# Turning the attention output for the output product by transposing DMAs

## What was changed

The text output is split into high and low fp16 parts in SBUF (the high one by ScalarE, the low one by GpSimd), and one transposing DMA from the sync queue turns both (1280 columns). The image weights are split likewise and laid out as high, low, high in 240 of 256 columns; a second transposing DMA turns them. The matching rows of the image values are copied once into a table of the same packing, so that the three products of the image weights become two. TensorE's six transposes per tile and the two operations that emptied them from PSUM are gone. In the sync queue's loop both transposing DMAs, with their waits, stand ahead of the residual's load and of the stacking of the next tile's queries.

```diff
@@ -170,7 +170,11 @@
         rT = part(P, 2, 2, P, dt=F16)
         stats = part(P, 2, HEADS, W_G)
         text = part(P, HEADS, D)
-        oT = part(P, 2, CC + 1, P, dt=F16)
+        o_hl = part(P, 2 * CC * P + 2 * P, dt=F16)
+        oT = part(P, 2 * CC + 2, P, dt=F16)
+        wv_rows = part(P, 2, B, C, dt=F16)
         x_res = part(P, 2, C)
         y = part(P, 2, C)
         s_max = part(P, 2, HG + 2)
@@ -191,7 +195,7 @@
         ip_sum = part(P, HEADS)
         ip_inv = part(P, HEADS)
         ip_w = part(P, HEADS)
-        p_ip = part(P, P)
+        p_ip = part(P, NHN)
@@ -199,6 +203,9 @@
         (R_CTX, R_WK, R_WKI, R_WV, R_WVI, R_WQ, R_WO, KF, KIF, VF, AF, GF, G2F, WQF, WOF, C1, C2,
          RHO, WVF, YM, GSC, R_WVJ, SCR0, SCR1, SCR2, N_WVJ) = range(26)
         (N_CTX, N_WK, N_WKI, N_WV, N_WVI, N_WQ, N_WO, M0) = range(8)
+        TXT = CC * P
+        PIP = 2 * TXT
         def F(k):
             return fac[:, k:k + 1]
@@ -238,8 +245,9 @@
         ip_kept_ready, ip_ready = sem("ip_kept_ready"), sem("ip_ready")
         diff_ready, eip_ready, ipw_ready, pip_ready, pip_zero = (
             sem(n) for n in ("diff_ready", "eip_ready", "ipw_ready", "pip_ready", "pip_zero"))
-        oT_psum, oT_hi, oT_lo, y_psum, res_ready = (
-            sem(n) for n in ("oT_psum", "oT_hi", "oT_lo", "y_psum", "res_ready"))
+        text_hi, text_lo, pip_hi, pip_lo, oT_go, ld_text, ld_pip, ld_wv, y_psum, res_ready = (
+            sem(n) for n in ("text_hi", "text_lo", "pip_hi", "pip_lo", "oT_go", "ld_text", "ld_pip", "ld_wv",
+                             "y_psum", "res_ready"))
         y_ready = [sem("y_ready_0"), sem("y_ready_1")]
         block = stack.enter_context(nc.Block())
@@ -378,14 +386,36 @@
                             sp.dma_start(q_stack[32 * k:32 * k + 32, u, j, :],
                                          q_hl[32 * j:32 * j + 32, hl, :]).then_inc(ld_qs[u], 16)
+            def transpose_text(n):
+                sp.wait_ge(text_lo, n + 1)
+                sp.sem_inc(oT_go, 1)
+                if not before(n, 1):
+                    sp.wait_ge(y_psum, 2 * n)
+                    sp.sem_inc(oT_go, 1)
+                sp.dma_start_transpose(oT[:, 0:2 * CC], o_hl[:, 0:PIP]).then_inc(ld_text, 16)
+            def transpose_pip(n):
+                sp.wait_ge(pip_lo, n + 1)
+                sp.sem_inc(oT_go, 1)
+                sp.dma_start_transpose(oT[:, 2 * CC:], o_hl[:, PIP:]).then_inc(ld_pip, 16)
             inputs_read(sp)
             stack_queries(0, 0)
             stack_queries(1, 1)
             prepared(sp)
+            for rows, half, at, part_of in ((NHN, 0, 0, HI), (P - NHN, 0, NHN, HI), (2 * NHN - P, 1, 0, HI),
+                                            (96, 1, 2 * NHN - P, LO)):
+                first = P - NHN if (half, at) == (1, 0) else 0
+                sp.dma_start(wv_rows[at:at + rows, half], wv_hl[first:first + rows, part_of]).then_inc(ld_wv, 16)
             for n, u, _b, _f in tiles(sp):
                 if loads_ahead(n):
                     sp.wait_ge(xhat_ready, n + 1)
                     load_x(n + 2, u)
+                if not before(n, 2):
+                    transpose_text(n - 2)
+                    transpose_pip(n - 2)
                 if not before(n, 1):
                     if not before(n, 3):
                         residual_added(sp, n - 2)
@@ -395,8 +425,12 @@
                 if not before(n, 2):
                     residual_added(sp, n - 1)
                     sp.dma_start(out_t[n - 2], y[:, u, :]).then_inc(st_y[u], 16)
+            transpose_text(NT - 2)
+            transpose_pip(NT - 2)
             residual_added(sp, NT - 2)
             sp.dma_start(x_res[:, 1, :], x_t[NT - 1]).then_inc(ld_res[1], 16)
+            transpose_text(NT - 1)
+            transpose_pip(NT - 1)
             for n in (NT - 2, NT - 1):
                 residual_added(sp, n + 1)
                 sp.dma_start(out_t[n], y[:, n % 2, :]).then_inc(st_y[n % 2], 16)
@@ -467,7 +501,7 @@
             across(5, N_WKI)
             across(6, N_WVI)
             prepared(pool)
-            nc.gpsimd.memset(p_ip, 0.0).then_inc(pip_zero, 1)
+            nc.gpsimd.memset(o_hl[:, PIP:], 0.0).then_inc(pip_zero, 1)
             def norm_inverse(n, half):
@@ -480,10 +514,22 @@
                 pool.wait_ge(z_ready, n + 1)
                 if not before(n, 1):
-                    pool.wait_ge(oT_psum, n)
+                    pool.wait_ge(text_lo, n)
                 nc.gpsimd.tensor_tensor(text, stats[:, u, :, 0:D],
                                         repeated(z_rho.rearrange("p (h a) -> p h a", a=1), 2, D), ALU.mult
                                         ).then_inc(text_ready, 1)
+            def text_low(n):
+                pool.wait_ge(text_hi, n + 1)
+                nc.gpsimd.tensor_tensor(o_hl[:, TXT:PIP], text.rearrange("p h d -> p (h d)"), o_hl[:, 0:TXT],
+                                        ALU.subtract).then_inc(text_lo, 1)
+            def pip_low(n):
+                pool.wait_ge(pip_hi, n + 1)
+                nc.gpsimd.tensor_tensor(o_hl[:, PIP + NHN:PIP + 2 * NHN], p_ip, o_hl[:, PIP:PIP + NHN],
+                                        ALU.subtract).then_inc(pip_lo, 1)
             def residual(n, u):
                 pool.wait_ge(ld_res[u], (n - u + 2) * 8)
@@ -521,10 +567,17 @@
                         norm_inverse(n - 1, 1)
                     if g in (3, 4) and not before(n, 1) and not last_tile:
                         norm_inverse(n - 1, g - 3)
+                    if g == 0 and not before(n, 2):
+                        pip_low(n - 2)
+                    if g == 4 and not before(n, 1):
+                        text_low(n - 1)
+            pip_low(NT - 2)
             residual(NT - 2, 0)
             norm_inverse(NT - 1, 0)
             norm_inverse(NT - 1, 1)
             text_part(NT - 1, 1)
+            text_low(NT - 1)
+            pip_low(NT - 1)
             residual(NT - 1, 1)
@@ -716,12 +769,21 @@
                 act.wait_ge(diff_ready, n + 1)
                 nc.scalar.activation(e_ip, f_diff, ACT.Exp).then_inc(eip_ready, 1)
-            def out_high(n):
-                act.wait_ge(oT_psum, n + 1)
+            def text_high(n):
+                act.wait_ge(text_ready, n + 1)
                 if not before(n, 1):
-                    act.wait_ge(y_psum, 2 * n)
-                copy(oT[:, HI], ps_m[:, 0:C + P].rearrange("p (c s) -> p c s", c=CC + 1)
-                     ).then_inc(oT_hi, 1)
+                    act.wait_ge(ld_text, 16 * n)
+                copy(o_hl[:, 0:TXT], text.rearrange("p h d -> p (h d)")).then_inc(text_hi, 1)
+            def pip_high(n):
+                act.wait_ge(pip_ready, n + 1)
+                if before(n, 1):
+                    act.wait_ge(pip_zero, 1)
+                else:
+                    act.wait_ge(ld_pip, 16 * n)
+                copy(o_hl[:, PIP:PIP + NHN], p_ip)
+                copy(o_hl[:, PIP + 2 * NHN:PIP + 3 * NHN], p_ip).then_inc(pip_hi, 1)
             exps(0, 0, 0, 0)
             for n, u, _b, _f in tiles(act):
@@ -741,15 +803,18 @@
                     if not (known(i) and i < 1):
                         copy_stats(i - 1, (g - 1) % NG, u if g >= 1 else 1 - u)
                     if g == 0 and not before(n, 2):
-                        out_high(n - 2)
+                        pip_high(n - 2)
+                    if g == 3 and not before(n, 1):
+                        text_high(n - 1)
                     if g == 1 and loads_ahead(n):
                         row_squares(n + 2, u)
                     if g == (3 if known(n) and n + 1 >= NT else 4) and not before(n, 1):
                         exp_ip(n - 1)
-            out_high(NT - 2)
+            pip_high(NT - 2)
             copy_stats(NT * NG - 1, NG - 1, 1)
+            text_high(NT - 1)
             exp_ip(NT - 1)
-            out_high(NT - 1)
+            pip_high(NT - 1)
         @block.vector
@@ -993,16 +1058,11 @@
                 ts(ip_w, ip_inv, mask_sb[:, col], P_UP).then_inc(ipw_ready, 1)
                 dve.wait_ge(ipw_ready, n + 1)
                 if not before(n, 1):
-                    dve.wait_ge(oT_psum, n)
+                    dve.wait_ge(pip_lo, n)
                 nc.vector.tensor_tensor(
-                    p_ip[:, 0:NHN].rearrange("p (h n) -> p h n", n=NIP), e_ip,
+                    p_ip.rearrange("p (h n) -> p h n", n=NIP), e_ip,
                     repeated(ip_w.rearrange("p (h a) -> p h a", a=1), 2, NIP), ALU.mult
                 ).then_inc(pip_ready, 1)
-            def out_low(n):
-                dve.wait_ge(oT_hi, n + 1)
-                nc.vector.tensor_tensor(oT[:, LO], ps_m[:, 0:C + P].rearrange("p (c s) -> p c s", c=CC + 1),
-                                        oT[:, HI], ALU.subtract).then_inc(oT_lo, 1)
             def add_residual(n, u, half):
@@ -1015,7 +1075,6 @@
                     out=y[:, u, cols], in0=ps[:, BANK_M + half, 0:HALF], scalar=F(YM),
```

(32 more changed lines are left out.)

## The program it belongs to

```python
q = heads(hidden_states @ W_q)
k_t = heads(text_ehs @ W_k)
v_t = heads(text_ehs @ W_v)
scores_t = jnp.einsum('bhsd,bhtd->bhst', q, k_t) * attn_scale
probs_t = jax.nn.softmax(scores_t, axis=-1)
text_out = jnp.einsum('bhst,bhtd->bhsd', probs_t, v_t)
text_out = text_out.transpose(0, 2, 1, 3).reshape(B, S, C)
k_ip = heads(ip_ehs @ W_k_ip)
v_ip = heads(ip_ehs @ W_v_ip)
attn_scores = jnp.einsum('bhsd,bhnd->bhsn', q, k_ip) * attn_scale
qsem = jnp.einsum('bhst,bte->bhse', probs_t, text_ehs)
qsem = _l2norm(qsem)
ip_n = _l2norm(ip_ehs)
sem = jnp.einsum('bhse,bne->bhsn', qsem, ip_n)
fused = attn_scores + SEM_SCALE * sem
probs_ip = jax.nn.softmax(fused, axis=-1)
probs_ip = probs_ip * spatial_mask[None, None, :, None]
ip_out = jnp.einsum('bhsn,bhnd->bhsd', probs_ip, v_ip)
ip_out = ip_out.transpose(0, 2, 1, 3).reshape(B, S, C)
out = text_out + IP_SCALE * ip_out
out = out @ W_out + b_out
out = out + residual
```

## The kernel as it stood

| | |
|---|---|
| time, median of 3 runs | 839.17 us (838.71 to 839.88) |
| the profiled execution | 839.9 us, span 838.1 us, mean granted clock 0.974 |
| busy share of the span | PE 92%, DVE 83%, ACT 69%, POOL 57% |
| from 400 to 500 us | PE busy 98.68 us, DVE 90.01, ACT 80.12, POOL 67.67, DMA share 0.26, granted clock 1.00 |
| chain that ended last | PE 69%, DVE 9%, issue 3%, SPq 2%, ACT 2% |
| the 512 DMAs of stacked queries, 40 KB each | 1.9 us from issue to landing |

### Profiler output for the unedited kernel

One profiled execution on the slowest core, in us unless ns is written; L12 is line 12 of the kernel. 1 busy time (PEld: TensorE's weight loads), 2 busy tenths in 40 slices (PEclk: granted clock), 3 DMA queues, 4 the chain that ended last, 5 costly groups with the idle time before them and its releaser, 6 DMA issues.

```text
span 838.1 us, 25668 instructions
## 1 busy us (share of the span) xinstructions
PE 767.4 (92%) x8509; PEld 657.9 (78%) x8509; DVE 695.8 (83%) x2584; ACT 579.7 (69%) x1593; POOL 475.1 (57%) x734
## 2 busy tenths in 40 slices
PE   5995928899999999999999999999999999999884
PEld 3663727788888888888888888888888888888772
DVE  5538757898898889988889998989899989899863
ACT  1123658777777777788777777777777777787730
POOL 1211013666666666666666666666666666666652
PEclk9997969999999999999999999999999999999997
DMA  9583120222222222222222222222222222222110
GB/s 327 192 199 126 33 62 27 64 78 77 77 78 78 78 78 78 78 78 78 78 77 75 73 71 75 73 69 78 77 77 75 76 76 77 74 77 60 54 32 32
DMA packets 49892, 70.10 MB, mean 84 GB/s; under 512 B 15320, under 2 KB 31720, under 8 KB 49840
## 3 DMA queue, kind: packets, MB, share of 16 engines
q1 hardware_dynamic: 49840, 69.45, 28.0%
HBM read 36.41 MB, written 10.49 MB: 56 GB/s over the span
## 4 chain that ended last, share of the span: by engine, by line
PE 69%; DVE 9%; issue 3%; SPq 2%; ACT 2%; POOL 1%; DMA 0%; POOLq 0%; DVEq 0%; ACTq 0%
PE ps L1224 15%; PE ps L1188 15%; PE ps L1243 14%; PE ps L1259 6%; PE ps L1200 6%; DVE area L925 3%; DVE area L1004 3%; PE ps L1250 3%; PE ps L1226 3%; PE ps L1212 3%; SPq L378 2%; PE ps L1176 2%; PE ps L1266 2%; ACT area L709 1%; DVE area L760 1%
## 5 line engine op out<-in xcount | busy, mean ns | idle before, releaser
L603 ACT ACTIVATE area<-ps 128x512 f16<-128x512 f32 (+7 forms) x624 | 275.7, 465 | 151.8 <-PE ps L1259 53.6
L709 ACT ACTIVATE area<-ps,area,row_c 128x150 f32<-128x150 f32 x640 | 257.6, 495 | 1.5
L1243 PE MATMUL ps<-t_main,area 128*128 128x187 f16 x1920 | 203.0, 246 | 2.5 <-ACT area L603 1.5
L501 POOL TENSOR_TENSOR area<-area,p_up 128x128 f32<-128x128 f32 x160 | 64.2, 401 | 206.9 <-ACT area L709 203.3
L925 DVE TENSOR_REDUCE area<-ps 128x4 f32<-128x600 f32 x160 | 125.1, 782 | 54.9 <-PE ps L1200 48.1
L1243 PEld LDWEIGHTS ps<-t_main,area 128*128 128x128 f16 x1920 | 157.1, 98 | 16.6 <-issue 10.5
L943 DVE CUSTOM_DVE_ANT_0 area<-ps,area 128x150 f32<-128x150 f32 x640 | 161.0, 307 | 9.1 <-PE ps L1250 9.1
L1224 PE MATMUL ps<-wo_hl,area 128*128 128x320 f16 x960 | 162.1, 303 | 6.5 <-DVE area L1004 5.9
L764 DVE SCALAR_TENSOR_TENSOR area<-ps,area 128x512 f16<-128x512 f32 (+2 forms) x256 | 158.7, 650 | 3.3 <-ACT area L603 1.5
L1188 PE MATMUL ps<-area,wq_hl 128*128 128x128 f16 x2400 | 145.8, 220 | 3.2 <-DVE area L764 3.2
L1188 PEld LDWEIGHTS ps<-area,wq_hl 128*128 128x128 f16 x2400 | 138.1, 98 | 7.8 <-issue 3.9
(11 more groups left out here) (111 smaller groups left out, 940.9 us busy)
## 6 DMA issues: line engine op xcount, KB each, us to landing
area<-area SPq DMA_DIRECT2D x512, 40.0 KB, 1.9
x_in<-in_x SPq DMA_DIRECT2D x32, 320.0 KB, 3.0
area<-in_x SPq DMA_DIRECT2D x32, 320.0 KB, 3.3
out<-area SPq DMA_DIRECT2D x32, 320.0 KB, 2.3
area<-in_L_xattn_W_k SPq DMA_DIRECT2D x2, 1280.0 KB, 10.2
area<-in_L_xattn_W_v SPq DMA_DIRECT2D x1, 2560.0 KB, 17.7
area<-in_L_xattn_W_k_ip SPq DMA_DIRECT2D x1, 2560.0 KB, 10.1
area<-in_L_xattn_W_v_ip SPq DMA_DIRECT2D x1, 2560.0 KB, 10.4
```

The costliest lines, as they stand in the source:

```text
L603: return nc.scalar.activation(o, i, ACT.Copy, scale=scale)
L709: last = nc.scalar.activation(e[:, g, j, :], src, ACT.Exp, bias=s_bias[:, par, j // 2, j % 2:j % 2 + 1], scale=row_c[:, u:u + 1])
L1243: nc.tensor.matmul(ps[:, BANK_N + pr, hh * W:(hh + 1) * W], eT[:, par, e_part, j * P:(j + 1) * P], t_main[:, t_part, b, g * HG + j, :], st ...
```

## Timing with the edit

The kernel now needs 12.8% more time.

The changed kernel takes 947.99 us (942.25 to 950.57, 4 runs) against 839.52 us before: a ratio of 1.1284, 95% interval 1.1261 to 1.1307. It is 108 us slower; 945 us was forecast.

What follows compares the result with a forecast made beforehand. The held-up stacking of the next tile's queries closes a loop that sets the period: from 21.56 to 24.5 to 25.5 us, 3 to 4 us over 30 tiles, 90 to 120 us more; 945 us, 8 in 10 between 885 and 1030.

Steps and rivals of the forecast that it cites:

- The other side: Whole kernel: copies and DMAs are quick, the loop has unseen slack, TensorE's gain mostly stays, 800 us; chance of faster 0.12.
- TensorE's saving: Per tile on TensorE: six fp32 transposes (0.9 us) and output products (1.2 us) go, 2.1 us, 67 us over 32 tiles.
- The loop: Stacking, its scores, 10.4 us of TensorE-bound work to the next statistics copy, back to stacking: period 24.5 to 25.5 us.
- the 1.9 us to landing: Stacking of the next tile's queries: after 10.05 us of issues, 1.9 us until they are there, at about 414.8.
- The issue of a transposing DMA: Sync queue, ahead of the stacking: priced by no row, taken as 0.5 to 1.5 us.
- The large text transpose: The text output's transposing DMA: if slow, it would add more to the loss; no size given.
- four of 36 products ... two remain, 1.2 us less: TensorE at the output: six image products take 1.8 us per tile; with two remaining, 1.2 us less.
- rightly expected to wait: GpSimd, until now idle 4.54 us before its split at 403.34, also waits at the image weights' split; no cost given.

## Afterwards

### Why the prediction was right

**The main cause** is that the change puts the wait for the split image weights, and the issue of their transposing DMA, ahead of the stacking of the next tile's queries in the one in-order sync queue. The stacking starts some 4.2 us after its data are ready, where it started 0.1 us after before, and the scores of the next tile wait for it, 85.1 us in all against 2.3 before. The kernel before with nothing but a comparable wait ahead of the stacking (3.68 us) took 916.6 instead of 839.0 us; the changed kernel with the two copies that feed the wait moved up took 848.3 instead of 948.0 us. The other side, that the loop has enough slack to keep TensorE's saving, falls with this: the slack was 1.2 us or less.

**The loop.** The prediction followed it from the stacking over its scores to the next copy of statistics and back, and gave 24.5 to 25.5 us per tile. The mean is 25.35 us, so the mechanism was right, but that the sum fits so well is partly luck, since errors cancelled. From the start of the stacking to its scores it was put at 12.3 us. In the tile that was read after the change it is 11.4 us, since the 1.9 us to landing run from the start of the last issue, not from its end. The slack before the change was thus 415.45 - 414.2 = 1.2 us in the tile that was read (the last issue starts 9.46 us after the first), not 0.6. The hold-up was 4.15 us more than before, not 3.8. In that tile, at full clock, the loop takes 24.3 us. The mean is 1.0 us longer for two reasons that the prediction didn't have. In 16 of 28 tiles TensorE's clock had fallen after the wait; there the stretch from the scores to GpSimd's subtraction took 11.68 us, in the other 12 it took 10.61 us, 0.6 us per tile on average, 17 us in all. And in some tiles the stacking's issues were slower, another 0.3 us per tile.

**The issue of a transposing DMA** had no row and was taken as 0.5 to 1.5 us. It measured 1.18 us for 256 columns and 1.37 us (median) for 1280. The large text transpose did no harm to the stacking: it landed 3.4 us after its issue, some 6 us before the other one was issued. The Trainium skill, "VectorE: DVE Perf Modes", section "The three transpose paths", gives 1309 ns for a DMA transpose of 128x128 in two bytes; ten in a row by that estimate would be 13 us for the text. The trace doesn't bear this sum out: all ten blocks in one DMA landed in 3.4 us.

**TensorE's saving was sized wrongly.** The one step that failed, without harm to the forecast, is "four of 36 products ... two remain, 1.2 us less". Three products become two in each of the two halves, so four of the six image products remain. And a product's mean of 299 ns is its own length, while products overlap: a pass of six (five for the text, one for the image weights) starts 0.82 us after the pass before it, 0.137 us for each product. Two products are 0.27 us; with 0.9 us for six transposes the saving is 1.2 us per tile, 37 us in 32 tiles, not 2.1 and 67. It changed nothing in the outcome, since TensorE no longer set the period.

**Why not even that shows.** With the image transpose left out and the copies early, the stacking starts 0.1 us after its data and TensorE waits only 4.7 us for GpSimd's split, and the kernel is 0.3% faster than before, 3 us and not 37. TensorE's idle time from 400 to 500 us grew from 1.32 to 6.59 us, 5.27 us over 100/21.55 = 4.6 tiles, 1.14 us per tile: the whole saving. It is spent waiting for ScalarE's exponentials (39.1 us in all, 10.0 before) and for VectorE's low part of x (15.9 us, 3.2 before). The transposes stood between the scores of groups 0 and 1. From the scores at 399.58 us to the next ones it was 3.83 us in the kernel before; without the transposes it is still 3.85 us, with 0.83 us of waiting for the exponentials. That the low part of x comes later fits the 0.73 us copy of the text that ScalarE now has to do just ahead of the high part of x; it wasn't tried alone.

**GpSimd** was rightly expected to wait. It costs 20.3 us of TensorE's waits at the transpose of the rest in the changed kernel. Leaving out the image transpose while the late copies remained took 864.1 us, with TensorE waiting 20.6 us there; moving the copies up as well took 836.8 us. The late copies thus cost 27 us even where nothing in the sync queue waits for them. How the two hold-ups share the loss of the changed kernel wasn't separated.

**Transposing against plain.** Plain DMAs of the same bytes in the same places took 915.8 us, 32 us less. The trace says that a transposing issue takes 0.66 us more than a plain one, 21 us over 32 tiles. Nearly all of the rest is TensorE's clock: with plain DMAs it had fallen in 5 of 28 tiles, with transposing ones in 16, and at the same clock the stretch behind the scores takes 10.6 us in both.

### What to carry to other kernels

A queue that runs in program order has a critical item like any engine does: before putting a wait ahead of it, find when its data are ready and when its reader starts, and count the slack (here 1.2 us or less, on 11.4 us of issue and landing). What brought back 99.7 of the 108 us was not in the new DMA but two engines upstream, in moving 0.42 us of copies a few instructions earlier; even so the kernel stayed 1% slower than before the change. Work taken off the busiest engine shows only where that engine isn't held by a dependency chain of the same length; look at the waits of the stretch that gets shorter, and count pipelined products by the distance of their starts, not by their mean length.

### What the runs showed of the hardware that wasn't expected

The new idle time also costs clock. Stretches of the changed kernel, by window (PE busy in us with its instructions, then further engines, the granted clock third from the end):

```profile
615.00:618.00 3.00, 0.24 (x4) 0.25 (x5) 0.00 (x0) 1.25 (x3) 3.00 (x3) 1.00 0.39 117
618.00:621.00 3.00, 3.00 (x27) 2.93 (x26) 2.43 (x5) 2.23 (x6) 0.59 (x1) 0.59 0.76 206
621.00:624.00 3.00, 3.00 (x48) 3.00 (x47) 2.67 (x18) 0.95 (x3) 1.27 (x3) 0.84 0.35 62
```

TensorE was busy only 0.24 us of the 3 us up to 618, waiting 3.43 us for the stacked queries, and the granted clock of the next 3 us was 0.59, which is mostly the lower level of 1.2 GHz; later it is back at 2.4 GHz. Six products with the tables, 0.65 us elsewhere, took up to 1.15 us there. From the scores to GpSimd's subtraction this tile took 11.68 us, against 10.47 in the tile at 451 us, whose clock stayed at 1.00. (The tile as a whole took 26.4 us against 24.3; the other 0.8 us is the stacking, whose issues were slower.) The Trainium skill, "TensorE: Matmul & The Clock Gate", section "Part 1: The HAM clock gate (the "warmup" mystery)", says that the gate halves the clock when the array has been idle; this trace agrees for 16 of 28 tiles. In the other 12 the clock stayed at 1.00 after waits of 2.5 to 3.4 us. With shorter waits fewer tiles lost clock: 16 of 28 with 2.8 us per wait on average (changed kernel), 5 with 2.2 us (plain DMAs in place of the transposing ones) and 3 with 2.3 us (the kernel before with nothing but a wait ahead of the stacking). The kernel before holds 1.00 from 164 to 770 us.

A transposing DMA inside SBUF is cheap to land and dear to issue: 1.18 us on the queue against 0.52 for a plain one of the same 256 columns, and 2.3 against 1.8 us from issue to landing. It didn't slow the DMAs behind it: the stacking took 11.66 us on average from its start to the scores either way.
